# Two expert sums and four raw weight buffers in the expert stage of a decoder layer

## The edit

Routing now starts with the loads of the raw weights of four experts, and then fills a second sum, `odd_sum` in DRAM, with zeros. In the expert stage the raw weights have four buffers, and each load is issued four experts ahead. Even experts add onto `out`, odd ones onto `odd_sum`, and an add waits for the one two experts back. The remainders of the down weights are made on VectorE instead of GpSimd; the 64 lower down rows are loaded once, and the doubled rows of the last two matmuls are made from what is in SBUF or left out. At the end both sums are loaded, added on VectorE in four pieces, and stored to `out`. Only the core of the diff is shown.

```diff
+class ExpertWeights:
+    AHEAD = 4
+    def __init__(self, nc, ctx, w_gate, w_up, w_down):
+        m = Phase(nc, ctx, "ew")
+        self.gate_up, self.down = (w_gate, w_up), w_down
+        self.raw = m.sb("raw", [P, self.AHEAD, 2, C, I])
+        self.rawd = m.sb("rawd", [P, self.AHEAD, 2, D])
...
+    def load_gate_up(self, sp, e, i):
+        for n, w in enumerate(self.gate_up):
+            sp.dma_start(self.raw[:, i, n].rearrange("p c f -> p (c f)"),
+                         self.expert(w, e).rearrange("a (p c) f -> p (a c f)", c=C)).then_inc(self.ld_w[i], 16)
+    def load_down(self, sp, e, i):
+        w, rest = self.expert(self.down, e), I - P
+        sp.dma_start(self.rawd[:, i, 0, :], w[:, 0:P, :].rearrange("a p d -> (a p) d")).then_inc(self.ld_d[i], 16)
+        sp.dma_start(self.rawd[0:rest, i, 1, :], w[:, P:I, :].rearrange("a p d -> (a p) d")).then_inc(self.ld_d[i], 16)
...
+            for e in range(weights_of.AHEAD):
+                weights_of.load_gate_up(sp, e, e)
+                weights_of.load_down(sp, e, e)
+            sp.wait_ge(s_zero, 1)
+            sp.dma_start(odd_sum.rearrange("(n p) d -> p n d", p=P),
+                         zero[:].unsqueeze(1).to_broadcast([P, NT, D])).then_inc(st_zero, 16)
+            sp.wait_ge(st_zero, 16)
...
+    RING, DL = weights_of.AHEAD, 2
+    PIECES = 4
+    out_pieces, odd_pieces = [a.rearrange("(p i n) d -> p i (n d)", p=P, i=PIECES) for a in (out, odd_sum)]
...
-        dl = m.sb("dl", [P, 2, 2, D], F32R)
+        dl = m.sb("dl", [P, 2, D], F32R)
...
-        hl = m.sb("hl", [P, 2, CAP], F32R)
+        hl = m.sb("hl", [P, 2, 2, CAP], F32R)
...
+        even = m.sb("even", [P, PIECES, NT // PIECES * D])
+        piece = NT // PIECES * D
+        odd = [flat[:, i * piece:(i + 1) * piece] for flat in (
+            rawd[:].rearrange("p k c d -> p (k c d)"), raw[:].rearrange("p k n c f -> p (k n c f)")) for i in range(2)]
...
-            def load(e, i, r):
-                wait(sp, s_wl, 2 * e - 2)
-                for n, w in enumerate((w_gate, w_up)):
-                    sp.dma_start(raw[:, i, n].rearrange("p c f -> p (c f)"), expert(w, e).rearrange("a (p c) f -> p (a c f)", c=C)).then_inc(ld_w[i], 16)
-                wait(sp, s_dl, e - 1)
-                w = expert(w_down, e)
-                sp.dma_start(rawd[:, i, 0, :], w[:, 0:P, :].rearrange("a p d -> (a p) d")).then_inc(ld_d[i], 16)
-                for rows in (slice(0, R), slice(R, P)):
-                    sp.dma_start(rawd[rows, i, 1, :], w[:, P:I, :].rearrange("a p d -> (a p) d")).then_inc(ld_d[i], 16)
             def step(e, k, r):
-                if not isinstance(e, int) or e < E - 2:
-                    load(e + 2, k % 2, 2 * r + k // 2 + 1)
-            def first():
-                load(0, 0, 0)
-                load(1, 1, 0)
+                if not isinstance(e, int) or e < E - RING:
+                    wait(sp, s_wl, 2 * e + 2)
+                    weights_of.load_gate_up(sp, e + RING, k)
+                    wait(sp, s_dl, DL * e + DL)
+                    weights_of.load_down(sp, e + RING, k)
             def last():
                 for k in range(RING):
                     sp.wait_ge(st_y[k], 16 * CT * E // RING)
-            loop(sp, first, step, last)
+                for i in range(PIECES):
+                    sp.dma_start(even[:, i], out_pieces[:, i]).then_inc(ld_sum[i], 16)
+                    sp.dma_start(odd[i], odd_pieces[:, i]).then_inc(ld_sum[i], 16)
+                for i in range(PIECES):
+                    sp.wait_ge(s_sum[i], 1)
+                    sp.dma_start(out_pieces[:, i], even[:, i]).then_inc(st_out, 16)
+                sp.wait_ge(st_out, 16 * PIECES)
...
-            def low(e):
-                pool.wait_ge(s_dh, START + e + 1)
-                pool.tensor_tensor(dl[:, e % 2], rawd[:, e % 2], dh[:, e % 2].bitcast(F32), ALU.subtract).then_inc(s_dl, 1)
             def add(e):
                 pool.wait_ge(s_yA, START + e + 1)
                 pool.wait_ge(s_yD, START + e + 1)
-                if e > 0:
-                    pool.wait_ge(st_y[(e - 1) % RING], 16 * CT * ((e - 1) // RING + 1))
+                if e > 1:
+                    pool.wait_ge(st_y[(e - 2) % RING], 16 * CT * ((e - 2) // RING + 1))
                 for j in range(CT):
                     at = CT * e + j
-                    pool.indirect_dma_start(out=out, out_offset=bass.IndirectOffsetOnAxis(target[:, at:at + 1], 0),
+                    pool.indirect_dma_start(out=odd_sum if e % 2 else out, out_offset=bass.IndirectOffsetOnAxis(target[:, at:at + 1], 0),
...
-                low(e)
...
-                act.wait_ge(ld_d[i], 48 * (r + 1))
+            def down_weights(e, i, k, r):
+                act.wait_ge(ld_d[k], 32 * (r + 1))
                 wait(act, s_dn, 2 * e - 2)
-                act.activation(dh[:, i], rawd[:, i], ACT.Copy).then_inc(s_dh, 1)
+                act.activation(dh[:, i, 0], rawd[:, k, 0], ACT.Copy).then_inc(s_dh, 1)
+                act.activation(dh[0:R, i, 1], rawd[0:R, k, 1], ACT.Copy).then_inc(s_dh, 1)
...
+                act.activation(hh[R:2 * R, i, 1], h[0:R, i, 1], ACT.Copy).then_inc(s_hh, 1)
...
+            def down_weights(e, i, k):
+                dve.wait_ge(s_dh, START + 2 * e + 1)
+                dve.tensor_tensor(dl[:, i], rawd[:, k, 0], dh[:, i, 0].bitcast(F32), ALU.subtract).then_inc(s_dl, 1)
+                dve.wait_ge(s_dh, START + 2 * e + 2)
+                dve.tensor_tensor(dh[R:2 * R, i, 1], rawd[0:R, k, 1], dh[0:R, i, 1].bitcast(F32),
+                                  ALU.subtract).then_inc(s_dl, 1)
...
-                dve.wait_ge(s_hh, START + 2 * e + 2)
-                dve.tensor_tensor(hl[:, i], h[:, i, 0], hh[:, i, 0].bitcast(F32), ALU.subtract).then_inc(s_hl, 1)
-                dve.tensor_tensor(hh[R:2 * R, i, 1], h[0:R, i, 1], hh[0:R, i, 1].bitcast(F32), ALU.subtract).then_inc(s_hl, 1)
+                dve.wait_ge(s_hh, START + 3 * e + 2)
+                dve.tensor_tensor(hl[:, i, 0], h[:, i, 0], hh[:, i, 0].bitcast(F32), ALU.subtract).then_inc(s_hl, 1)
+                dve.tensor_tensor(hl[0:R, i, 1], h[0:R, i, 1], hh[0:R, i, 1].bitcast(F32), ALU.subtract).then_inc(s_hl, 1)
...
+                if ahead:
+                    down_weights(e + 1, 1 - i, (k + 1) % RING)
...
+            def last():
+                store(E - 1, (E - 1) % RING, (E - 1) // RING)
+                for i in range(PIECES):
+                    dve.wait_ge(ld_sum[i], 32)
+                    dve.tensor_tensor(even[:, i], even[:, i], odd[i], ALU.add).then_inc(s_sum[i], 1)
...
-                pe.wait_ge(s_dl, START + e + 1)
+                pe.wait_ge(s_dl, START + 2 * e + 2)
+                pe.wait_ge(s_hh, START + 3 * e + 3)
...
-                    pe.matmul(by[j][:], hh[:, i, 1, at], dl[:, i, 1], start=False, stop=True).then_inc(s_dn, 1)
+                    pe.matmul(by[j][:], hl[0:R, i, 1, at], dh[0:R, i, 1], start=False, stop=True).then_inc(s_dn, 1)
...
```

More of the change, by code:

```diff
@@ L1183, in _, with expert, route @@
             batches(pe, boundary, middle)
-def route(nc, consts, logits, token, target, xn3):
+class ExpertWeights:
[5 more added lines that the diff above has]
+        self.rawd = m.sb("rawd", [P, self.AHEAD, 2, D])
+        self.ld_w = [m.sem(f"ld_w{i}") for i in range(self.AHEAD)]
+        self.ld_d = [m.sem(f"ld_d{i}") for i in range(self.AHEAD)]
+        ctx.callback(m.clear)
+    def expert(self, a, e):
+        return a[e:e + 1] if isinstance(e, int) else a[bass.ds(e, 1)]
+    def load_gate_up(self, sp, e, i):
[6 more added lines that the diff above has]
+        sp.dma_start(self.rawd[0:rest, i, 1, :], w[:, P:I, :].rearrange("a p d -> (a p) d")).then_inc(self.ld_d[i], 16)
+def route(nc, consts, logits, token, target, xn3, weights_of, odd_sum):
     NONE = E * CAP
@@ L1223, in route @@
         nothing = m.sb("nothing", [P, 1, P], F32R)
+        zero = m.sb("zero", [P, D])
+        s_zero, st_zero = m.sem("zeroed"), m.sem("st_zero")
         pos = m.ps("pos", [P, 2, NT // 2, E])
@@ L1251, in _ @@
             pool.memset(nothing[:].bitcast(F32), 0.0).then_inc(s_c, 1)
+            pool.memset(zero[:], 0.0).then_inc(s_zero, 1)
             pool.wait_ge(s_place, 1)
@@ L1371, in _, with experts @@
             dve.wait_ge(s_slot, 2)
-def experts(nc, ident, token, target, xn3, w_gate, w_up, w_down, out):
+def experts(nc, ident, token, target, xn3, weights_of, odd_sum, out):
     R = I - P
-    RING = 4
+    RING, DL = weights_of.AHEAD, 2
+    PIECES = 4
+    out_pieces, odd_pieces = [a.rearrange("(p i n) d -> p i (n d)", p=P, i=PIECES) for a in (out, odd_sum)]
     with ExitStack() as ctx:
         m = Phase(nc, ctx, "ex")
-        raw = m.sb("raw", [P, 2, 2, C, I])
-        rawd = m.sb("rawd", [P, 2, 2, D])
+        raw, rawd, ld_w, ld_d = weights_of.raw, weights_of.rawd, weights_of.ld_w, weights_of.ld_d
         wh = m.sb("wh", [P, 2, C, 3, P], F32R)
@@ L1397, in experts @@
         by = [m.ps(f"by{i}", [P, D]) for i in range(2)]
```

(67 more changed lines are left out.)

## What the kernel has to compute

```python
def _moe(x, router_weight, gate_proj, up_proj, down_proj):   # E, I, TOPK = (64, 192, 8), D = 512, CAP = 256
    ...
    topw, topi = jax.lax.top_k(probs, TOPK)
    ...
    xe = jnp.zeros((E, CAP, d), x.dtype).at[se, pos].set(xf[tok], mode='drop')
    h = jax.nn.silu(jnp.einsum('ecd,edi->eci', xe, gate_proj)) * jnp.einsum('ecd,edi->eci', xe, up_proj)
    ye = jnp.einsum('eci,eid->ecd', h, down_proj)
    contrib = jnp.where(valid[:, None], ye[se, posc], 0.0) * flat_w[order][:, None]
    out = jnp.zeros((m, d), x.dtype).at[tok].add(contrib)
    return out.reshape(b, s, d)
...
x = x + _L0_attn_ref(_layernorm(x, axis=-1), ...)
x = x + _L0_xattn_ref(_layernorm(x, axis=-1), ctx_2048, ...)
x = x + _L0_ffn_ref(_layernorm(x, axis=-1), ...)
```

## The kernel as it stood

| | us |
|---|---|
| median of 3 runs | 1918.99 (1910.86 to 1924.21) |
| profiled execution, its own time | 1923.88 |
| span of its profile | 1921.7 |
| busy in the span: TensorE, VectorE, ScalarE, GpSimd | 1530.8, 1063.2, 1028.2, 752.1 |
| routing stage ends, first loads of expert weights are issued | 1244.46 |

### One profiled run, no edit

One profiled execution on the slowest core, in us unless ns is written; L12 is line 12 of the kernel. 1 busy time (PEld: TensorE's weight loads), 2 busy tenths in 40 slices (PEclk: granted clock), 3 DMA queues, 4 the chain that ended last, 5 costly groups with the idle time before them and its releaser, 6 DMA issues. The chain is left out here.

```text
span 1921.7 us, 30328 instructions
## 1 busy us (share of the span) xinstructions
PE 1530.8 (80%) x10066; PEld 1162.7 (61%) x10066; DVE 1063.2 (55%) x1907; ACT 1028.2 (54%) x1918; POOL 752.1 (39%) x494
## 2 busy tenths in 40 slices
PE   3898988989678888988988952688878888788883
PEld 2676776777564274265266230577777777677773
DVE  4766666676454265256247237766555555555553
ACT  3545554555436836936945930355555555555551
POOL 2444344444200000000000002058888888788875
PEclk9999999999889998988989975589999999999987
DMA  5000000000010020020020010178889898889995
GB/s 195 1 24 12 23 23 13 23 22 8 20 44 1 6 84 1 1 89 1 1 88 1 1 62 0 35 231 233 232 242 239 232 242 229 237 227 241 243 241 79
DMA packets 86096, 188.60 MB, mean 98 GB/s; under 512 B 14505, under 2 KB 14761, under 8 KB 86000
## 3 DMA queue, kind: packets, MB, share of 16 engines
q1 hardware_dynamic: 56752, 117.93, 19.6%
q0 software_dynamic: 28672, 68.33, 15.6%
q10 hardware_dynamic: 576, 0.98, 0.2%
HBM read 143.53 MB, written 46.66 MB: 99 GB/s over the span
## 5 line engine op out<-in xcount | busy, mean ns | idle before, releaser
L1494 POOL DMA_INDIRECT out_dram<-ex_y,target x128 | 240.8, 1882 | 87.0 <-DMA out_dram<-ex_y,target 50.1
L1577 DVE TENSOR_TENSOR ex_wl<-ex_raw,ex_wh 128x1024 fp32r<-128x1024 f32 (+1 forms) x128 | 138.9, 1125 | 221.7 <-ACT ex_wh L1522 221.7
L893 ACT ACTIVATE stage<-xa_ring 128x1024 f32<-128x1024 f32 x256 | 239.0, 1039 | 23.4 <-PE xa_ring L1115 23.4
L793 POOL TENSOR_TENSOR xa_ve<-xa_mv,xa_eps 128x4 f32<-128x4 f32 x8 | 1.6, 202 | 583.6 <-DVE xa_mv L915 583.6
L273 POOL TENSOR_TENSOR sa_prob<-sa_prob,sa_rinv 128x1024 f32<-128x1024 f32 x64 | 121.3, 1896 | 244.8 <-DVE sa_rinv L436 244.8
L331 ACT ACTIVATE sa_prob<-sa_sc_ps,sa_nmax 128x256 f32<-128x256 f32 x256 | 118.0, 473 | 111.1 <-DVE sa_nmax L423 111.1
L1626 PE MATMUL ex_bx<-ident,ex_xg 128*128 128x128 f32 x512 | 79.6, 305 | 116.5 <-DMA ex_xg<-xn,token 116.5
L1479 POOL DMA_INDIRECT ex_xg<-xn,token x128 | 129.4, 1011 | 104.3 <-issue 93.6
L1522 ACT ACTIVATE ex_wh<-ex_raw 128x1024 fp32r<-128x1024 f32 (+1 forms) x128 | 100.7, 834 | 120.0 <-DMA ex_raw<-in_L_ffn_up_proj_dram 116.8
L1485 POOL TENSOR_TENSOR ex_dl<-ex_rawd,ex_dh 128x1024 fp32r<-128x1024 f32 x64 | 155.0, 2422 | 10.6 <-ACT ex_dh L1527 9.2
L1127 PE MATMUL xa_out<-stage,xa_v 128*17 128x512 f32 x1024 | 140.2, 619 | 21.5 <-ACT stage L893 13.1
(11 more groups left out here) (215 smaller groups left out, 4249.0 us busy)
## 6 DMA issues: line engine op xcount, KB each, us to landing
ex_raw<-in_L_ffn_gate_proj_dram SPq DMA_DIRECT2D x64, 384.0 KB, 4.0
ex_raw<-in_L_ffn_up_proj_dram SPq DMA_DIRECT2D x64, 384.0 KB, 5.9
ex_rawd<-in_L_ffn_down_proj_dram SPq DMA_DIRECT2D x64, 256.0 KB, 2.7
ex_rawd<-in_L_ffn_down_proj_dram SPq DMA_DIRECT2D x128, 128.0 KB, 2.9
sa_x<-in_x_dram SPq DMA_DIRECT2D x16, 256.0 KB, 2.6
x<-sa_x SPq DMA_DIRECT2D x16, 256.0 KB, 2.0
stage<-in_ctx_dram SPq DMA_DIRECT2D x16, 256.0 KB, 3.6
stage<-x SPq DMA_DIRECT2D x16, 256.0 KB, 4.5
```

The costliest lines, as they stand in the source:

```text
L893: act.activation(prob[:, u // 2 % 2, 2 * (u % 2):2 * (u % 2) + 2, :], ring[u % 3][:], ACT.Exp, scale=D2 ** -0.5).then_inc(s_ex[u % 3], 1)
L1494: pool.indirect_dma_start(out=out, out_offset=bass.IndirectOffsetOnAxis(target[:, at:at + 1], 0), in_=y[:, e % RING, j, :], in_offset=None ...
L1577: dve.tensor_tensor(lo, src, hi.bitcast(F32), ALU.subtract).then_inc(s_wl, 1)
```

## Expected

The prediction took the chain of ordered adds to bound the expert loop, then TensorE and the DMA engines: 1919 - 84 (loop at 9.0 us an expert) + 38 (join) = 1873, stated as 1875 us, range 1845 to 1912 us.

## On the chip

New time over old: 0.9582, so faster.

The changed kernel takes 1838.43 us (median of 4 runs, 1835.34 to 1839.82), beside 1918.86 us for the kernel before (median of 4 runs): a ratio of 0.9582 (95% interval 0.9546 to 0.9618), 80 us less. The profiled execution took 1835.34 us, its span is 1833.4 us.

A forecast was written before the change was run, and what follows sets the result against it.

The forecast's parts named there:

- The add after add chain binds, two sums free it: Expert loop: each add waits for the last to land, 10.3 us an expert; with two sums the chain allows about 5.
- the pace of the DMA engines: Expert loop after the change: 139 MB takes 582 us at 239 GB/s or 527 at 264; taken 576, 84 us saved.
- The join: At the end: 8.4 MB read and 4.2 MB written at about 390 GB/s, 38 us with latency and additions.
- Zeroing and early loads hide in routing: Routing stage: zeroing the second sum (11 us) is hidden; some 4.7 MB of weights load while DMA engines idle.
- VectorE had room: Expert loop: VectorE, busy 313 of 550 us before, has room for the remainders.
- No doubled rows: Expert loop: one 128 KB down load is no longer made twice, so 2.38 MB an expert becomes 2.25 MB.
- The way to the other side: Expert loop stays at 10 us an expert with DMA engines full, join paid for nothing: about 1940 us; slower given 0.09.

## Afterwards

### Why the prediction was right in direction and wrong in size

The measured outcome has this main cause: the old loop of 9.98 us an expert was held on GpSimd by two cycles of nearly one length, the adds in order (9.4 us where they bind alone) and GpSimd's own instructions (9.0 us), and the change shortened both, so that the loop fell to TensorE's pace of 8.3 to 8.4 us. Each alone does less: on the kernel before, the two sums alone brought 9.02 us an expert (1880 us in all, with a join of 35 us), the remainders on VectorE alone 9.44 us (1890 us). Taken back alone, each costs most of the gain: with adds that wait for the last one again the changed kernel took 1900 us, with the remainders on GpSimd again 1936 us (there as two operations of 3.4 us together, where the kernel before had one of 2.4 us). Not shown is whether the loop needs the four raw buffers and the early loads to reach this pace: no run frees both cycles with two buffers, and with the two sums alone ScalarE still waited 55 of 350 us for up weights.

Point by point:

- **"The add after add chain binds, two sums free it" was half of it.** The prediction set 5 us an expert for the freed chain and went on to TensorE and the DMA engines. It passed over GpSimd itself, and took the 20.7 us between two landings for two experts that each wait for a landing. The chain of waits between these landings runs through GpSimd's own instructions instead:

```profile
1619.30 1.57 POOL out_dram L1494
1620.87 0.30 issue
1621.18 1.16 POOL ex_xg L1479
1622.33 0.30 issue
1622.64 0.99 POOL ex_xg L1479
1623.65 1.52 POOL ex_dl L1485
```

  So in this stretch only every second expert waited for a landing. The lines view of before, 1350 to 1700 us (busy us, mean ns of one, then idle us before it), has what was needed:

```profile
L1494 POOL DMA_INDIRECT out_dram<-ex_y,target x69 | 133.4, 1933 | 42.6 <-DMA out_dram<-ex_y,target 26.1 <-issue 16.5
L1485 POOL TENSOR_TENSOR ex_dl<-ex_rawd,ex_dh 128x1024 fp32r<-128x1024 f32 x35 | 84.0, 2400 | 0.8
L1479 POOL DMA_INDIRECT ex_xg<-xn,token x70 | 70.3, 1005 | 21.3 <-issue 20.1 <-ACT ex_y L1548 1.2
```

  Only 26.1 of the 350 us, 0.8 us an expert, were waits for a landing; without them GpSimd still needs, as an estimate, some 9.4 us an expert (324 us over 69 adds, two an expert). With the two sums alone it measured 9.02, in part as the adds' own instructions also became shorter, means of 1.76 and 1.82 us instead of 1.93. The move of the remainders, 2.4 us an expert, which the prediction noted only as work for which VectorE has room, is what let the two sums count.

- **The step that failed in the sum is the pace of the DMA engines.** The prediction took 9.0 us an expert, 139 MB in 576 us or 241 GB/s. That lies at the low end of its two rates, the 239 GB/s of a stretch of 10 us with a DMA share of 0.98 and 264 GB/s from the whole loop (231 over 0.88 is nearer 263). The bytes were right: 271 GB/s times 8.29 us are 2.25 MB. Neither rate was a ceiling: the change moved 271 GB/s, the same kernel with the lower rows loaded twice 286 GB/s in the same time, and with the last down matmul over 128 rows instead of 64 it moved 296 GB/s at a share of 1.05. The limit was TensorE, for which the prediction had 8.4 us in hand. With 8.3 us for 9.0 its own sum gives 1919 - 64 x (10.3 - 8.3) + 38, or 1829 us, against 1838 measured. Part of that nearness is luck. The 10.3 us of the old loop were read off one pair of adds, and its mean was 9.98, so the sum saves 20 us too much; the end grew by 20 us and not by 38, and the first gate matmul came 5.5 us earlier, which nearly makes up for it. The 8.4 us came from a stretch at a granted clock of 0.93 and held no 64-row matmuls; with 128 rows throughout and the clock at 1.00 TensorE needed 7.66 us an expert.

- **The join was right in size:** 38 us forecast, 35.8 measured, on the path in full. The prediction left out that part of it comes back, as the end before it shrank: the last adds no longer queue up behind each other, and from the last matmul to the last landing there are 9 us where the kernel before needed 25 to its end.

- **Zeroing and early loads hide in routing:** the gates are stored at 1235.2 us, before the change at 1238.4. **VectorE had room:** it is busy 281 of 350 us.

- **"No doubled rows" was costed as DMA bytes only.** The bytes were worth nothing here: loading them again changed the time by less than the runs differ. On TensorE, the 64-row matmul that replaced the doubled rows cost 48 us: with 128 rows in it, the lower 64 of them zeros, the kernel took 1790 us.

- **The way to the other side** (about 1940 us, because two adds in flight slow each other and the gathers) did not come about: no add waited for a landing.

The Trainium skill states, on its page TensorEngine Tiling (Array Packing), section Key Properties, that "Changing tiling mode (not just tile) drains the TensorE". The trace fits this, with a number: the change to 64 rows and the change back each add 0.20 us to a matmul of 0.23 us, and at both the weight load no longer runs beside the matmul ahead of it.

### What to carry to other kernels

A wait at the head of a loop's chain is worth only its own idle time until the next cycle of nearly the same length: add up what the waiting engine does itself, instructions and the gaps between them, before pricing the wait away. A busy share of the DMA engines near 1 is no ceiling; load them a little more in the same loop and see whether the time moves. When fewer rows replace doubled or padded ones, look at what a change of row count costs TensorE between full matmuls.

### What the runs showed of the hardware that was not expected

A DMA share near 1 does not say that nothing more can be moved. Over 350 us of the loop, 0.89 went with 236 GB/s before the change and 1.02 with 271 after it. With the lower rows loaded twice it was 1.06 with 286, and with 128 rows in the last matmul 1.05 with 296.

Work taken from GpSimd also shortened operations on VectorE. The remainder of the gate and up weights, lines view by shape over 1350 to 1700 us, before and then after the change:

```profile
L1577 DVE TENSOR_TENSOR ex_wl<-ex_raw,ex_wh 128x1024 fp32r<-128x1024 f32 x35 | 54.9, 1567 | 128.8 <-ACT ex_wh L1522 128.8
```

```profile
L1611 DVE TENSOR_TENSOR ex_wl<-ew_raw,ex_wh 128x1024 fp32r<-128x1024 f32 x42 | 51.5, 1226 | 21.5 <-ACT ex_wh L1554 21.5
```

One operation fell from a mean of 1567 ns to 1226. With the two sums alone, where GpSimd's subtraction stayed but fell at another time, this operation also took 1225 ns, and the mean of a 128x256 subtraction on VectorE rose from 416 to 672 ns instead. That mean hides two kinds: 35 of 39 took 0.41 us, and the four with GpSimd's subtraction of 2.41 us inside them took 2.9 to 3.1 us. The Trainium skill says, on the page GPSIMD Engine Reference, section 8. Key points, that GpSimd shares its SBUF interfaces with VectorE and that VectorE instructions with two SBUF inputs can contend for them; these subtractions have two, and the trace agrees in that the slow one is whichever ran beside GpSimd's. Two operations on parts also cost GpSimd more than one on the whole: means of 1.3 and 1.9 us against 2.4, and the one on 64 partitions, half as many elements, took the 1.9.
